# Three more x buffers and moved transposes in the first FFN of an eight-core macaron layer

## The chip, the cores and the metric

One Trainium2 chip, 8 cores. Each core works on one batch element (2048 tokens by 2048 features) with its own copy of all weights; nothing is exchanged between cores. The time of an execution is that of its slowest core, in device microseconds.

## What is computed

Cut to what matters, for one batch element `x` of 2048 x 2048:

```python
x = x + 0.5 * ffn(layernorm(x), W)
x = x + rglru_block(layernorm(x), Wl, Wr, conv, Wa, Wi, lam, Wo)   # width 2560
x = x + 0.5 * ffn(layernorm(x), W)

def ffn(x, W):
    alpha = max(mean(|W|), 1e-8);  w_q = clip(round(W / alpha), -1, 1)
    beta = max(rowmax(|x|) / 127, 1e-8);  x_q = clip(round(x / beta), -127, 127)
    return (x_q @ w_q.T) * alpha * beta
```

The change is in the first line alone, the first FFN, and in how its result is normalised for the second line.

## The kernel before, in words

Each engine has a program of its own, written out by hand in the order in which it executes; semaphores with counted values tie them together. Nothing is reordered by a planner: an instruction that waits holds all behind it on its engine, and on GpSimd and SyncE, which issue the DMAs, all transfers behind it.

The tokens are 16 tiles of 128. In the first FFN, tile j passes through these steps:

- **load** (GpSimd, `load_x`): 1 MB from `xN` into an x buffer, 8 KB a partition. There are five buffers (NX[0] = 5), tile j in buffer j % 5, so load j + 5 waits for the store of tile j and for its normalised copy (`zn_done`).
- **moments** (VectorE, `moments`): mean and variance. **rstd** and **center** (ScalarE): 1/sqrt(variance), and `y` = mean - x. `y` is a single buffer, so center of tile j waits for the quantise of tile j - 1.
- **largest** (VectorE, `largest`): max of |y|, and four small steps to the scale. **scale** (ScalarE): y times the scale. **quantise** (VectorE, `quantise`): rounds to `xq`, a single buffer too.
- **turn** (SyncE, `turn_xq`): a DMA transpose of `xq` to `xqT`. Tiles 0 to 2 are transposed by TensorE instead, during the start.
- **FFN** (TensorE, `ffn_half`): two halves (h = 0, 1) of 1024 output columns, each of 16 chunks c of two matmuls with 512 columns. A half ends in one of the PSUM tiles 0 to 2. Tile 3's first half is run after the three first tiles, whose order is by weight chunk (`first_tiles`).
- **evacuate** (VectorE, `evacuate`): adds the half to x in its buffer, with the row sum. After the second half comes **mean**, then the store to `s_x1` (GpSimd, `store_x`).
- **squares**, **normalise** (ScalarE): the second layer norm of the tile, to `zn`, a single buffer that also holds the scratch of squares; so squares of tile j waits for the transposes of tile j - 1.
- **flip** (TensorE, `flip_zn`): 16 transposes of `zn` into PSUM tile 3. **zn_out** (ScalarE): two copies from there to the z tiles, the input of the projections that follow.

TensorE's order before: `ffn_half(3, 0)`, flip 0, `ffn_half(3, 1)`, flip 1, `ffn_half(4, 0)`, flip 2, `ffn_half(4, 1)`, flip 3, then for each tile j from 5 both halves and flip j - 1. Flip 15 lies in the second projection (L949), which starts right after flip 14.

ScalarE's loop before, for j from 4: squares(j-1), rstd(j+2), center(j+2), normalise(j-1), scale(j+2), zn_out(j-1). VectorE's loop, for j from 5, which the change leaves as it is: evacuate(j-1, 1), mean(j-1), quantise(j+1), moments(j+2), evacuate(j, 0), largest(j+2). So moments of tile j + 2 stands behind the evacuation of the second half of tile j - 1. GpSimd's loop: store(j), load(j+5).

Ahead of this stage the weight (16 MB) streams in, its mean is formed (up to 69 us), and VectorE and ScalarE quantise it in 32 half chunks (`wqd` counts them, up to 116 us). The loads of x0 to x4 are issued in between. Lines: L502 load_x, L512 store_x, L525 the DMA transpose, L835 the FFN matmul, L904 flip, L1137 and L1138 rstd, L1145 center, L1151 scale, L1180 squares, L1184 to L1187 normalise, L1194 zn_out, L1236 weight quantise, L1447 moments, L1454 to L1458 largest, L1473 quantise, L1490 evacuate.

Of the kernel before, what the change touches and what calls it, by code (L numbers as in the profile page):

```python
# [16 lines left out]
D = 2048  # L17
# [1 line left out]
KD = D // 128  # L19
KH = H // 128  # L20
NTL = T // 128
NX = (5, 7)
C32 = float(np.float32(1.5 * 2.0 ** 23))
VBL, VBR, VBA, VBI, VCB, VLAM, VCW, VMS2, VMS1, VSP = 0, 20, 40, 60, 80, 100, 120, 200, 220, 240
NVEC = 200
# [227 lines left out]
def allocate(nc, E_, M, S):  # L253
    base = (nc.sbuf_base + 31) // 32 * 32

    def at(name, cols, dtype, kb):
        return nc.alloc_sbuf_tensor_at(name, [128, cols], dtype, offset=base + int(kb * 1024))
# [3 lines left out]
    M.wqh = [[at("wq%d_%d" % (h, c), 1024, F8, wq_kb(h, c)) for c in range(KD)] for h in range(2)]  # L261
    M.w4 = [[at("w4_%d_%d" % (g, i), 1024, F8, kb + i) for i in range(4)] for g, kb in enumerate((132, 136))]
    M.wt = [[at("wt%d_%d" % (g, i), 1024, F8, kb + i) for i in range(4)] for g, kb in enumerate((140, 144))]
    x1 = [at("x%d" % i, D, F32, 132 + 8 * i) for i in range(5)]
    y1 = at("y", D, F32, 180)
    xq1 = at("xq", D, F16, 196)
    M.zn = at("zn", D, F16, 200)
# [71 lines left out]
    def sems(name, n):  # L339
        return [sem("%s%d" % (name, i)) for i in range(n)]  # L340
# [14 lines left out]
    S.wqd = sem("wqd")  # L355
    S.wsa = sem("wsa")
    S.wq_st = sem("wq_st")
    S.x_in = sems("x_in", NX[1])
    S.x_st = sems("x_st", NX[1])
    S.last_st = sem("last_st")  # L360
    S.bn_done = sem("bn_done")
    S.bs_done = sem("bs_done")
# [91 lines left out]
def tok(M, what, j, k=1):  # L454
    return M.tok[what][:, j:j + k]
# [27 lines left out]
    return M.wf[c][:, half(h)]  # L483


def x_count(f, j):

    s = j % NX[f]
    earlier = len(range(s, NTL, NX[0])) if f == 1 and s < NX[0] else 0
    return 16 * (j // NX[f] + 1 + earlier)  # L490


def load_x(eng, M, S, f, j):
    src = M.xN if f == 0 else M.s_x2
    s = j % NX[f]
    if j >= NX[f]:
        eng.wait_ge(S.x_st[s], x_count(f, j - NX[f]))
        if f == 0:
            eng.wait_ge(S.zn_done, j - NX[f] + 1)
    if f == 1:  # L500
        wait_x2(eng, S, j)
    eng.dma_start(out=M.x[f][s][:], in_=src[rows(j), :]).then_inc(S.x_in[s], 16)  # L502


def store_x(eng, M, S, f, j):
    dst = M.s_x1 if f == 0 else M.OUT
    if f == 0:
        eng.wait_ge(S.ev_pair, ffn_done(j))
    else:
        eng.wait_ge(S.w_ev, max(wino_done(j // 2, p) for p in ((P7, P4) if j % 2 else (P2, P3))))  # L510
    s = j % NX[f]
    eng.dma_start(out=dst[rows(j), :], in_=M.x[f][s][:]).then_inc(S.x_st[s], 16)  # L512


def sync_program(sp, M, S):
# [113 lines left out]
            load_xs(n + 4)  # L629
    for j in range(4, NTL):  # L630
        turn_xq(1, j)
    s = 15 % NX[1]
    for k, (a, b) in enumerate(((1024, 2048), (0, 512), (512, 1024))):
        sp.wait_ge(S.w_ev, wino_done(NPAIR - 1, P4) + k - 1 if k else wino_done(NPAIR - 1, P7))
        sp.dma_start(out=M.OUT[rows(15), a:b], in_=M.x[1][s][:, a:b]).then_inc(S.last_st, 16)
# [14 lines left out]
def gpsimd_program(po, M, S):  # L650
# [12 lines left out]
        po.dma_start(out=M.w22[s % 3][:], in_=M.WP[weight_tile(s)][:, 3072:4096]).then_inc(S.w22_in[s % 3], 16)  # L663

    def add_bo(j):
        po.wait_ge(S.x_st[j % NX[0]], x_count(0, j))
        po.dma_start(out=M.s_x1[rows(j), :], in_=M.vbo.to_broadcast([128, D]),
                     accum_op=ALU.add).then_inc(S.bo_acc, 16)

# [17 lines left out]
    def load_w4(c):  # L687
        if c == 0:
            po.wait_ge(S.wq_st, 16 * 32)
            po.wait_ge(S.zn_done, NTL)  # L690
            po.wait_ge(S.x_st[0], x_count(0, 15))
            po.wait_ge(S.x_st[1], x_count(0, 11))
        if c >= 2:
            po.wait_ge(S.tw, 4 * (c - 1))
        for i, piece in enumerate((P1, B12, P2, P3)):
            po.dma_start(out=M.w4[c % 2][i][:],
                         in_=M.s_w8[piece][:, c * 1024:(c + 1) * 1024]).then_inc(S.w4_in[c % 2], 16)
# [4 lines left out]
            po.dma_start(out=M.s_w8[piece][:, c * 1024:(c + 1) * 1024],  # L702
                         in_=M.wt[c % 2][i][:]).then_inc(S.wt_st[c % 2], 16)

    for j in range(NTL):
        store_x(po, M, S, 0, j)
        if j + NX[0] < NTL:
            load_x(po, M, S, 0, j + NX[0])
        if j == 13:
            po.wait_ge(S.xq_turned, turned(0, 15))  # L710
            load_w21(0)
            load_w22(0)
            load_wv(1)
# [118 lines left out]
def tensor_program(pe, M, S):  # L832
# [17 lines left out]
    def ffn_half(j, h):  # L850
        pe.wait_ge(S.xq_turned, turned(0, j))
        pe.wait_ge(S.ev_pair, ffn_free(j, h))
        for c in range(KD):
            ffn_mm(j, h, c, 0)
            mm = ffn_mm(j, h, c, 1)
        mm.then_inc(S.mm_pair, 1)

    def wino_product(n, p):
        a, b, sums = M.xqT[1][2 * n % 4], M.xqT[1][(2 * n + 1) % 4], M.S[n % 2]
# [37 lines left out]
    def flip_zn(j):  # L897
        pe.wait_ge(S.zn_done, j + 1)
        if j == 0:
            pe.wait_ge(S.ev_pair, 4)  # L900
        else:
            pe.wait_ge(S.tz_cp, 2 * j)
        for c in range(KD):
            t = pe.transpose(M.ptr[3][:, c * 128:(c + 1) * 128], M.zn[:, c * 128:(c + 1) * 128],  # L904
                             M.ident[:])
            if c % 8 == 7:
                t.then_inc(S.tz_pe, 1)
# [13 lines left out]
        first_tiles(1, (j,), range(2))  # L921
    first_tiles(1, range(3), range(2, KD))
    for j in range(3, NTL):
        ffn_half(j, 0)
        if j == 3:
            flip_zn(0)
        if j == 4:
            flip_zn(2)
        ffn_half(j, 1)
        flip_zn(1 if j == 3 else j - 1)  # L930

    for n, (b, p) in enumerate(PROJ):
        if n == 0:
# [191 lines left out]
def scalar_program(a, M, S):  # L1125
# [14 lines left out]
    def center(f, j):  # L1140
        g = 16 * f + j
        a.wait_ge(S.bn_done, g + 1)
        if g >= 1:
            a.wait_ge(S.xq_done, g)
        a.activation(out=M.y[f][:], in_=M.x[f][j % NX[f]][:], func=AF.Identity, scale=-1.0,  # L1145
                     bias=mv(M, g, MEAN)).then_inc(S.y_done, 1)

    def scale(f, j):
# [5 lines left out]
    def spread(j):  # L1154

        a.wait_ge(S.tk_done, j // 4 + 1)
        a.wait_ge(S.x_in[j % NX[1]], x_count(1, j))
        if j:
            a.wait_ge(S.xq_done, 16 + j)
        a.activation(out=M.y[1][:], in_=M.x[1][j % NX[1]][:], func=AF.Identity, scale=tok(M, NS2, j),  # L1160
                     bias=tok(M, NB2, j)).then_inc(S.v_done, 1)

    def sum_abs(c):
# [10 lines left out]
    def squares(j):  # L1174
        a.wait_ge(S.mean_done, j + 1)
        if j == 0:
            a.wait_ge(S.wsa, 8)
        else:
            a.wait_ge(S.tz_pe, 2 * j)
        then(a.activation(out=M.zsc[:], in_=M.x[0][j % NX[0]][:], func=AF.Square, bias=l2(j, NEGM),  # L1180
                          accum_out=l2(j, SSQ)))

    def normalise(j):
        then(a.activation(out=l2(j, LN2), in_=l2(j, SSQ), func=AF.Ln, scale=1.0 / D, bias=misc(M, EPS)))  # L1184
        then(a.activation(out=l2(j, RS2), in_=l2(j, LN2), func=AF.Exp, scale=-0.5))
        then(a.activation(out=l2(j, NB), in_=l2(j, NEGM), func=AF.Identity, scale=l2(j, RS2)))
        a.activation(out=M.zn[:], in_=M.x[0][j % NX[0]][:], func=AF.Identity, scale=l2(j, RS2),  # L1187
                     bias=l2(j, NB)).then_inc(S.zn_done, 1)

    def zn_out(j):  # L1190
        for q in range(2):
            z = M.Z[q][j // 8][:].rearrange("p (c t) -> p c t", t=1024)
            a.wait_ge(S.tz_pe, 2 * j + q + 1)
            a.activation(out=z[:, :, rows(j % 8)],  # L1194
                         in_=M.ptr[3][:, half(q)].rearrange("p (c t) -> p c t", t=128),
                         func=AF.Copy).then_inc(S.tz_cp, 1)
# [232 lines left out]
def vector_program(v, M, S):  # L1429
# [584 lines left out]
```

## Time and profile before

| | us |
|---|---|
| median of 3 runs | 1920.09 (1916.69 to 1920.59) |
| profiled execution, its own time | 1915.9 |
| span of its slowest core (core 7) | 1914.3 |
| spans of the other cores | 1901.0 to 1912.8 |
| mean granted TensorE clock | 0.995 to 0.998 of full |

The profile is of core 7. Its span runs from the first to the last instruction; all start times below are counted from the span's start. A row of a timeline merges equal instructions that follow one another: start, duration in us, engine, line, operation, output and input, their number, and in brackets how long the engine had been idle before and what ended it. The ends of matmuls are modelled, so rows of TensorE overlap by some tenths of a microsecond; differences between starts are what the prediction counts with.

### The profile page before, as it was taken

What the parts mean: (1) busy time and instruction counts of PE and PEld (TensorE: products, weight loads), DVE (VectorE), ACT (ScalarE), POOL (GpSimd) and SP (SyncE); (2) the same over time, 40 slices, a digit from 0 to 9 for tenths busy, and PEclk for the clock granted to TensorE, in tenths of its full rate; (3) what the DMA queues carried; (4) which work ended last, traced back from release to release, by engine and by line L of the source; (5) the groups of instructions that cost most, each with busy time, mean ns of one, the idle gap of its engine ahead of it and who ended that gap; (6) DMA issues with size and microseconds to landing.
All of it is one profiled execution on the core that took longest, in us unless ns stands there. A gap on an engine that the chain in (4) does not pass through costs nothing.

```text
span 1914.3 us, 23907 instructions; the slowest of 8 cores (1901.0 to 1914.3 us)
## 1 busy us (share of the span) xinstructions
PE 1816.1 (95%) x8582; PEld 830.7 (43%) x8582; DVE 1166.0 (61%) x1352; ACT 795.5 (42%) x734; POOL 185.5 (10%) x320
## 2 busy tenths in 40 slices
PE   0598999999999999999999999999999999999998
PEld 0244444444444444434444444444444444444443
DVE  6665662543337777746665656656666656675554
ACT  4678775222223333334656565665661000001110
POOL 2000101032211111000000000000001000000000
PEclk9999999999999999999999999999999999999999
DMA  9656555479996776766554645445349667657763
GB/s 294 221 146 206 181 167 122 95 154 157 165 147 118 128 133 110 110 191 107 118 110 97 132 80 116 97 94 111 73 151 318 208 186 232 187 154 253 216 180 121
DMA packets 146245, 296.07 MB, mean 155 GB/s; under 512 B 70416, under 2 KB 74640, under 8 KB 133840
## 3 DMA queue, kind: packets, MB, share of 16 engines
q0 software_dynamic: 40160, 193.48, 44.6%
q1 hardware_dynamic: 105968, 101.05, 18.8%
q8 instruction: 70, 1.15, 0.3%
q14 instruction: 47, 0.39, 0.1%
HBM read 250.97 MB, written 113.25 MB: 190 GB/s over the span
## 4 chain that ended last, share of the span: by engine, by line
PE 84%; DMA 7%; DVE 4%; ACT 2%; issue 2%; POOL 1%; another core or an unknown queue 0%; SPq 0%; DVEq 0%; ACTq 0%; POOLq 0%
PE pp L1075 29%; PE pp L997 22%; PE pp L1090 13%; PE pp L884 9%; PE pp L835 9%; DMA wf<-WfT 3%; DMA gatB<-s_g 2%; PE pp L949 1%; DMA u<-s_u 1%; DVE uacc L1726 1%; DMA wr<-s_w 1%; PE pp L904 1%; DMA wgt<-WG 1%; DMA x<-xN 0%; DMA s_x<-x 0%
## 5 line engine op out<-in xcount | busy, mean ns | idle before, releaser
L835 PE MATMUL pp<-wq,xqT 128*128 128x512 fp8e4 x1024 | 226.8, 383 | 3.5 <-ACT wq L1236 2.9
L997 PE MATMUL pp<-tz,ws 128*128 128x512 f16 x912 | 204.9, 381 | 2.7 <-DVE pp L1703 2.7
L1075 PE MATMUL pp<-u,gs 128*128 128x512 bf16 x760 | 170.1, 379 | 2.8 <-DVE pp L1869 2.8
L1075 PE MATMUL pp<-u,wgt 128*128 128x512 bf16 x760 | 170.2, 379 | 0.0
L1075 PE MATMUL pp<-tu,gs 128*128 128x512 bf16 x760 | 170.2, 379 | 0.0
L835 PEld LDWEIGHTS pp<-wq,xqT 128*128 128x128 f16 x1024 | 100.3, 99 | 123.4 <-issue 8.4
L1090 PE MATMUL pp<-wo,gatB 128*128 128x512 bf16 x640 | 138.6, 379 | 1.4 <-DMA gatB<-s_g 1.4
L1090 PE MATMUL pp<-wo,gatA 128*128 128x512 bf16 x640 | 138.6, 379 | 0.0
L997 PEld LDWEIGHTS pp<-tz,ws 128*128 128x128 bf16 x912 | 89.6, 98 | 111.8 <-issue 5.4
L997 PE MATMUL pp<-z,wv 128*128 128x512 f16 x608 | 137.4, 379 | 0.0
L1573 DVE SCALAR_TENSOR_TENSOR z<-pp,tok,z 128x1024 f32<-128x1024 f32 (+1 forms) x57 | 71.9, 1264 | 78.8 <-PE pp L884 78.8
L1726 DVE SCALAR_TENSOR_TENSOR uacc<-rin,vecs,uacc 128x2045 f32<-128x2045 f32 (+1 forms) x40 | 93.9, 2348 | 37.8 <-ACT uacc L1316 35.7
L884 PE MATMUL pp<-wr,S 128*128 128x512 fp8e4 x512 | 113.3, 379 | 1.8 <-DMA wr<-s_w 1.8
L1075 PEld LDWEIGHTS pp<-u,gs 128*128 128x128 bf16 x760 | 74.3, 98 | 92.7 <-issue 3.2
L1075 PEld LDWEIGHTS pp<-u,wgt 128*128 128x128 bf16 x760 | 74.4, 98 | 89.6
L1075 PEld LDWEIGHTS pp<-tu,gs 128*128 128x128 bf16 x760 | 74.1, 98 | 90.1 <-issue 1.2
L1797 DVE TENSOR_TENSOR_SCAN gi<-ga,misc,gi 128x1024 f32<-128x1024 f32 x40 | 93.9, 2347 | 4.0 <-DVE gi L1791 4.0
L1090 PEld LDWEIGHTS pp<-wo,gatB 128*128 128x128 bf16 x640 | 62.6, 98 | 77.2 <-issue 1.9
L1090 PEld LDWEIGHTS pp<-wo,gatA 128*128 128x128 bf16 x640 | 62.6, 98 | 75.5
L1896 DVE TENSOR_TENSOR xs<-pp,xs 128x512 f32<-128x512 f32 x64 | 44.1, 689 | 76.8 <-PE pp L1090 76.7
L997 PEld LDWEIGHTS pp<-z,wv 128*128 128x128 bf16 x608 | 59.5, 98 | 71.7
L1160 ACT ACTIVATE yy<-z,tok,tok 128x2048 f32<-128x2048 f32 x16 | 33.5, 2094 | 136.6 <-DVE xqq L1475 126.3
(175 smaller groups left out, 2500.5 us busy)
## 6 DMA issues: line engine op xcount, KB each, us to landing
wgt<-WG POOLq DMA_DIRECT2D x20, 960.0 KB, 11.7
x<-xN POOLq DMA_DIRECT2D x16, 1024.0 KB, 6.9
wf<-WfT POOLq DMA_DIRECT2D x16, 1024.0 KB, 35.9
s_x<-x POOLq DMA_DIRECT2D x16, 1024.0 KB, 5.5
s_x<-vbo POOLq DMA_DIRECT2D x16, 1024.0 KB, 19.7
xs<-s_x SPq DMA_DIRECT2D x64, 256.0 KB, 4.9
s_x<-xs SPq DMA_DIRECT2D x64, 256.0 KB, 3.5
z<-s_x POOLq DMA_DIRECT2D x16, 1024.0 KB, 6.7
```

Source lines behind the costliest of these rows:

```text
L835: return pe.matmul(p[:, q * 512:(q + 1) * 512], M.xqT[0][j % len(M.xqT[0])][:, c * 128:(c + 1) * 128], M.wqh[h][c][:, q * 512:(q + 1) * 51 ...
L884: mm = pe.matmul(slot[:, q * 512:(q + 1) * 512], left[:, o + c * 128:o + (c + 1) * 128], M.wr[2 * p + c // 4][:, w:w + 512], start=(fresh ...
L904: t = pe.transpose(M.ptr[3][:, c * 128:(c + 1) * 128], M.zn[:, c * 128:(c + 1) * 128], M.ident[:])
L949: mm = pe.matmul(M.pr[n][:, q * 512:(q + 1) * 512], w, M.Z[k][p][:, o:o + 512], start=(i == 0), stop=(i == KD - 1))
L997: mm = pe.matmul(slot[:, q * 512:(q + 1) * 512], left[:, o + c * 128:o + (c + 1) * 128], right[:, m:m + 512], start=(fresh and c == 0), st ...
L1075: mm = pe.matmul(slot[:, k:k + 512], left[:, o + c * 128:o + (c + 1) * 128], right, start=(fresh and c == 0), stop=(c == 9), skip_group_ch ...
L1090: mm = pe.matmul(M.pq[wo_slot(n)][:, (n % 2) * 512:(n % 2 + 1) * 512], M.gat[tb // 8][c][:, (tb % 8) * 128:(tb % 8 + 1) * 128], w, start=( ...
L1160: a.activation(out=M.y[1][:], in_=M.x[1][j % NX[1]][:], func=AF.Identity, scale=tok(M, NS2, j), bias=tok(M, NB2, j)).then_inc(S.v_done, 1)
L1573: v.scalar_tensor_tensor(out, slot[:, cols], tok(M, SC2, 2 * n + j), out, ALU.mult, ALU.add).then_inc(S.w_ev, 1)
L1726: then(v.scalar_tensor_tensor(uacc[:, d:], rin[:, 0:T - d], vcol(VCW, 20 * (3 - d) + b), uacc[:, d:], ALU.mult, ALU.add))
L1797: v.tensor_tensor_scan(M.gi[kh][:], M.ga[:], M.gi[kh][:], misc(M, HL if kh else ZERO), ALU.mult, ALU.add).then_inc(S.g_scan, 1)
L1896: v.tensor_tensor(M.xs[n % NXS][:], M.pq[wo_slot(n)][:, (n % 2) * 512:(n % 2 + 1) * 512], M.xs[n % NXS][:], ALU.add).then_inc(S.wo_ev, 1)
```

## The change

- x buffers of the first FFN: 8 in place of 5. Tiles 0 to 7 have buffers 0 to 7; tiles 8 to 15 have buffers (j - 8) % 5. Buffers 5, 6 and 7 lie at 96, 104 and 112 KB, over weight chunks 11 to 14 and over the z tiles of tokens 1024 to 2047.
- Load 5 is issued once `wqd` is 29 (was: after store 0). Load 6 waits for the turn of tile 4, then stores 0 and 1 are issued, and load 7 waits for the turn of tile 5. From j = 2 on GpSimd issues store(j), and with j from 3 to 10 load(j+5) behind it.
- TensorE's flips stand inside the halves, behind the chunk that the table FLIPS gives: (tile, half, chunk): flip.
- ScalarE's order: tiles 5 to 7 are centred and scaled in one turn each with squares and normalise of tiles 1 to 3; then squares(j) goes with center(j+4) for j = 4 to 7, and with center(j+3) from j = 9 on. zn_out(8) waits for the stores of tiles 5, 6 and 7.
- VectorE: moments(5) and largest(5) stand ahead of evacuate(3, 0) and evacuate(3, 1). The loop is as it was.

The diff; left out are places where `j % NX[0]` only becomes `x_slot(0, j)`:

```diff
-NX = (5, 7)
+NX = (8, 7)
+FLIPS = {(3, 0, 15): 0, (4, 0, 15): 1, (5, 0, 10): 2, (6, 0, 8): 3, (6, 1, 15): 4, (7, 1, 12): 5,
+         (8, 1, 4): 6, (9, 1, 3): 7, (10, 0, 12): 8}
+FLIPS.update({(j, 1, 15): j - 1 for j in range(10, NTL)})
...
-    x1 = [at("x%d" % i, D, F32, 132 + 8 * i) for i in range(5)]
+    x1 = [at("x%d" % i, D, F32, kb) for i, kb in enumerate((132, 140, 148, 156, 164, 96, 104, 112))]
...
+def x_slot(f, j):
+    return j % 7 if f else j if j < 8 else (j - 8) % 5
...
+def x_before(f, j):
+    return j - NX[f] if f or j < 13 else j - 5
 def load_x(eng, M, S, f, j):
...
     if j >= NX[f]:
-        eng.wait_ge(S.x_st[s], x_count(f, j - NX[f]))
+        eng.wait_ge(S.x_st[s], x_count(f, x_before(f, j)))
         if f == 0:
-            eng.wait_ge(S.zn_done, j - NX[f] + 1)
+            eng.wait_ge(S.zn_done, x_before(f, j) + 1)
...
     load_x(po, M, S, 0, 4)
+    po.wait_ge(S.wqd, 29)
+    load_x(po, M, S, 0, 5)
     po.wait_ge(S.wqd, 2 * KD)
     load_wv(0)
...
-    for j in range(NTL):
+    po.wait_ge(S.xq_turned, turned(0, 4))
+    load_x(po, M, S, 0, 6)
+    store_x(po, M, S, 0, 0)
+    store_x(po, M, S, 0, 1)
+    po.wait_ge(S.xq_turned, turned(0, 5))
+    load_x(po, M, S, 0, 7)
+    for j in range(2, NTL):
         store_x(po, M, S, 0, j)
-        if j + NX[0] < NTL:
-            load_x(po, M, S, 0, j + NX[0])
+        if 3 <= j < 11:
+            load_x(po, M, S, 0, j + 5)
...
         for c in range(KD):
             ffn_mm(j, h, c, 0)
             mm = ffn_mm(j, h, c, 1)
-        mm.then_inc(S.mm_pair, 1)
+            if c == KD - 1:
+                mm.then_inc(S.mm_pair, 1)
+            if (j, h, c) in FLIPS:
+                flip_zn(FLIPS[j, h, c])
...
     for j in range(3, NTL):
-        ffn_half(j, 0)
-        if j == 3:
-            flip_zn(0)
-        if j == 4:
-            flip_zn(2)
-        ffn_half(j, 1)
-        flip_zn(1 if j == 3 else j - 1)
+        for h in range(2):
+            ffn_half(j, h)
...
     def zn_out(j):
+        if j == 8:
+            for i in (5, 6, 7):
+                a.wait_ge(S.x_st[i], x_count(0, i))
...
     zn_out(0)
-    squares(1)
-    normalise(1)
-    rstd(5)
-    center(0, 5)
-    zn_out(1)
-    squares(2)
-    scale(0, 5)
-    normalise(2)
-    zn_out(2)
-    for j in range(4, NTL):
-        squares(j - 1)
-        if j + 2 < NTL:
-            rstd(j + 2)
-            center(0, j + 2)
-        normalise(j - 1)
-        if j + 2 < NTL:
-            scale(0, j + 2)
-        zn_out(j - 1)
+    for j in range(5, 8):
+        rstd(j)
+        center(0, j)
+        squares(j - 4)
+        scale(0, j)
+        normalise(j - 4)
+        zn_out(j - 4)
+    for j in range(4, NTL - 1):
+        squares(j)
+        c = j + 4 if j < 8 else j + 3
+        if j != 8 and c < NTL:
+            rstd(c)
+            center(0, c)
+        normalise(j)
+        if j != 8 and c < NTL:
+            scale(0, c)
+        zn_out(j)
     squares(15)
     normalise(15)
...
     mean(2)
+    moments(0, 5)
     evacuate(3, 0)
-    moments(0, 5)
+    largest(0, 5)
     evacuate(3, 1)
     mean(3)
-    largest(0, 5)
     moments(0, 6)
     quantise(0, 5)
```

## Rows read from the trace of the kernel before

**Rows 1.** The page: span, chain that ended last, DMA issues of x

```profile
span 1914.3 us, 23907 instructions; the slowest of 8 cores (1901.0 to 1914.3 us)
...
PE 84%; DMA 7%; DVE 4%; ACT 2%; issue 2%; POOL 1%; another core or an unknown queue 0%; SPq 0%; DVEq 0%; ACTq 0%; POOLq 0%
...
x<-xN POOLq DMA_DIRECT2D x16, 1024.0 KB, 6.9
```

**Rows 2.** Timeline of TensorE through the first FFN

```profile
125.78 1.05 PE L904 MATMUL pp<-ident,zn 128*128 128x128 f16 x16 [0.64 <-ACT zn L1187]
...
150.87 1.86 PE L904 MATMUL pp<-ident,zn 128*128 128x128 f16 x16 [9.00 <-ACT zn L1187]
152.53 7.58 PE L835 MATMUL pp<-wq,xqT 128*128 128x512 fp8e4 x32
161.89 1.05 PE L904 MATMUL pp<-ident,zn 128*128 128x128 f16 x16 [1.78 <-ACT zn L1187]
...
191.30 1.06 PE L904 MATMUL pp<-ident,zn 128*128 128x128 f16 x16
192.19 13.98 PE L835 MATMUL pp<-wq,xqT 128*128 128x512 fp8e4 x64
206.00 1.06 PE L904 MATMUL pp<-ident,zn 128*128 128x128 f16 x16
...
324.55 7.07 PE L949 MATMUL pp<-z,wv 128*128 128x512 f16 x32
```

**Rows 3.** Stretches of one microsecond inside TensorE's longest gap (clock behind POOL)

```profile
145.00:146.00 1.00, 0.00 (x0) 0.00 (x0) 0.00 (x0) 0.85 (x3) 0.00 (x0) 1.00 1.03 434
...
147.00:148.00 1.00, 0.00 (x0) 0.00 (x0) 1.00 (x3) 0.91 (x3) 0.00 (x0) 0.50 0.76 320
```

**Rows 4.** Timeline of ScalarE: center, scale, zn_out, rstd, center

```profile
156.58 2.00 ACT L1145 ACTIVATE y<-x,sm 128x2048 f32<-128x2048 f32 x1
...
162.04 2.10 ACT L1151 ACTIVATE y<-y,misc,sm 128x2048 f32<-128x2048 f32 x1 [0.41 <-DVE sm L1458]
...
192.00 1.94 ACT L1194 ACTIVATE z<-pp 128x1024 f16<-128x1024 f16 x2 [0.33 <-PE pp L904]
...
197.28 0.29 ACT L1137 ACTIVATE sm<-sm,misc 128x1 f32<-128x1 f32 x1 [1.36 <-DVE sm L1449]
...
197.81 2.00 ACT L1145 ACTIVATE y<-x,sm 128x2048 f32<-128x2048 f32 x1
```

**Rows 5.** Timeline of VectorE: largest, evacuate, moments

```profile
158.68 2.29 DVE L1454 TENSOR_REDUCE sm<-y 128x1 f32<-128x2048 f32 x1 [6.92 <-ACT y L1145]
...
191.57 1.28 DVE L1490 SCALAR_TENSOR_TENSOR x<-pp,sm,x 128x1024 f32<-128x1024 f32 x1 [2.08 <-PE pp L835]
...
194.35 2.46 DVE L1447 BATCH_NORM_STATS2 bst<-x 128x6 f32<-128x512 f32 x4
```

**Rows 6.** Turns: SyncE's issues from tile 3 on; landings of turns 3, 4, 5

```profile
110.06 1.99 SPq L525 DMA_TRANSPOSE xqT<-xq  x1
...
122.59 179.92 SPq L525 DMA_TRANSPOSE xqT<-xq  x12
...
DMA to landing us min/median/max: 4.4/4.4/4.4
...
DMA to landing us min/median/max: 6.2/6.2/6.2
...
DMA to landing us min/median/max: 10.2/10.2/10.2
```

**Rows 7.** Landing of core 0's turn 5

```profile
DMA to landing us min/median/max: 12.7/12.7/12.7
```

**Rows 8.** Load 5 and store 1 (127.80, 128.33) landing; x0; load 9 alone

```profile
DMA to landing us min/median/max: 8.2/9.1/10.1
...
DMA to landing us min/median/max: 7.4/7.4/7.4
...
DMA to landing us min/median/max: 5.2/5.2/5.2
```

More of the change, by code:

```diff
@@ L357, in allocate @@
     S.wq_st = sem("wq_st")
-    S.x_in = sems("x_in", NX[1])
-    S.x_st = sems("x_st", NX[1])
+    S.x_in = sems("x_in", NX[0])
+    S.x_st = sems("x_st", NX[0])
     S.last_st = sem("last_st")
@@ L483, in wf_half @@
     return M.wf[c][:, half(h)]
+def x_slot(f, j):
+    return j % 7 if f else j if j < 8 else (j - 8) % 5
 def x_count(f, j):
-    s = j % NX[f]
-    earlier = len(range(s, NTL, NX[0])) if f == 1 and s < NX[0] else 0
-    return 16 * (j // NX[f] + 1 + earlier)
+    s = x_slot(f, j)
+    earlier = sum(x_slot(0, i) == s for i in range(NTL)) if f else 0
+    return 16 * (sum(x_slot(f, i) == s for i in range(j + 1)) + earlier)
+def x_before(f, j):
+    return j - NX[f] if f or j < 13 else j - 5
 def load_x(eng, M, S, f, j):
     src = M.xN if f == 0 else M.s_x2
-    s = j % NX[f]
+    s = x_slot(f, j)
     if j >= NX[f]:
-        eng.wait_ge(S.x_st[s], x_count(f, j - NX[f]))
+        eng.wait_ge(S.x_st[s], x_count(f, x_before(f, j)))
         if f == 0:
-            eng.wait_ge(S.zn_done, j - NX[f] + 1)
+            eng.wait_ge(S.zn_done, x_before(f, j) + 1)
     if f == 1:
@@ L510, in store_x @@
         eng.wait_ge(S.w_ev, max(wino_done(j // 2, p) for p in ((P7, P4) if j % 2 else (P2, P3))))
-    s = j % NX[f]
+    s = x_slot(f, j)
     eng.dma_start(out=dst[rows(j), :], in_=M.x[f][s][:]).then_inc(S.x_st[s], 16)
@@ L631, in sync_program @@
         turn_xq(1, j)
-    s = 15 % NX[1]
+    s = x_slot(1, 15)
     for k, (a, b) in enumerate(((1024, 2048), (0, 512), (512, 1024))):
@@ L665, in add_bo @@
     def add_bo(j):
-        po.wait_ge(S.x_st[j % NX[0]], x_count(0, j))
+        po.wait_ge(S.x_st[x_slot(0, j)], x_count(0, j))
         po.dma_start(out=M.s_x1[rows(j), :], in_=M.vbo.to_broadcast([128, D]),
@@ L690, in load_w4 @@
             po.wait_ge(S.zn_done, NTL)
-            po.wait_ge(S.x_st[0], x_count(0, 15))
-            po.wait_ge(S.x_st[1], x_count(0, 11))
+            po.wait_ge(S.x_st[0], x_count(0, 13))
+            po.wait_ge(S.x_st[1], x_count(0, 14))
         if c >= 2:
@@ L1144, in center @@
             a.wait_ge(S.xq_done, g)
-        a.activation(out=M.y[f][:], in_=M.x[f][j % NX[f]][:], func=AF.Identity, scale=-1.0,
+        a.activation(out=M.y[f][:], in_=M.x[f][x_slot(f, j)][:], func=AF.Identity, scale=-1.0,
                      bias=mv(M, g, MEAN)).then_inc(S.y_done, 1)
@@ L1156, in spread @@
         a.wait_ge(S.tk_done, j // 4 + 1)
-        a.wait_ge(S.x_in[j % NX[1]], x_count(1, j))
+        a.wait_ge(S.x_in[x_slot(1, j)], x_count(1, j))
         if j:
             a.wait_ge(S.xq_done, 16 + j)
-        a.activation(out=M.y[1][:], in_=M.x[1][j % NX[1]][:], func=AF.Identity, scale=tok(M, NS2, j),
+        a.activation(out=M.y[1][:], in_=M.x[1][x_slot(1, j)][:], func=AF.Identity, scale=tok(M, NS2, j),
                      bias=tok(M, NB2, j)).then_inc(S.v_done, 1)
@@ L1179, in squares @@
             a.wait_ge(S.tz_pe, 2 * j)
-        then(a.activation(out=M.zsc[:], in_=M.x[0][j % NX[0]][:], func=AF.Square, bias=l2(j, NEGM),
+        then(a.activation(out=M.zsc[:], in_=M.x[0][x_slot(0, j)][:], func=AF.Square, bias=l2(j, NEGM),
                           accum_out=l2(j, SSQ)))
@@ L1186, in normalise @@
         then(a.activation(out=l2(j, NB), in_=l2(j, NEGM), func=AF.Identity, scale=l2(j, RS2)))
-        a.activation(out=M.zn[:], in_=M.x[0][j % NX[0]][:], func=AF.Identity, scale=l2(j, RS2),
+        a.activation(out=M.zn[:], in_=M.x[0][x_slot(0, j)][:], func=AF.Identity, scale=l2(j, RS2),
                      bias=l2(j, NB)).then_inc(S.zn_done, 1)
     def zn_out(j):
+        if j == 8:
+            for i in (5, 6, 7):
+                a.wait_ge(S.x_st[i], x_count(0, i))
         for q in range(2):
@@ L1265, in left_out @@
         if e == 0:
-            a.wait_ge(S.x_st[4], x_count(0, 14))
+            a.wait_ge(S.x_st[4], x_count(0, 12))
         elif 4 <= e < 36:
@@ L1443, in moments @@
         g = 16 * f + j
-        s = j % NX[f]
+        s = x_slot(f, j)
         v.wait_ge(S.x_in[s], x_count(f, j))
@@ L1487, in evacuate @@
         v.wait_ge(S.mm_pair, ffn_seq(j, h) + 1)
-        x = M.x[0][j % NX[0]]
+        x = M.x[0][x_slot(0, j)]
         p = M.pp[ffn_bank(j, h)]
```

## The prediction

> **What bounds the kernel now.** I read the page first: the chain that ended last lies on TensorE for 84% [rows 1], so only TensorE's gaps, and the clock at which it runs, can give time. TensorE's timeline of the first FFN then shows where they are. Flip 0 waits 0.64 us, flip 2 waits 9.00 and flip 3 waits 1.78, all for ScalarE's zn; from 191.30 on each tile costs 14.70 (191.30 to 206.00) with no wait, up to L949 at 324.55 [rows 2]. So the stage has a fixed price: a tile's 64 matmuls take 206.00 - 192.19 = 13.81, that is 0.432 a chunk and 6.91 a half, and a flip 192.19 - 191.30 = 0.89 [rows 2]. From flip 0 at 125.78 to L949 there are 25 halves and 15 flips, 172.6 + 13.4 = 186.0, so with no wait L949 would start at 311.8. It starts at 324.55: 12.8 us are lost. The two large gaps are 10.8 of it. The slower clock is 1.3: in the long gap the granted clock is still full in 145 to 146 and at half, 1.2 GHz, in 147 to 148 [rows 3], and behind it flip 2 takes 1.86 for 1.05, and 32 matmuls 7.58 for the 7.07 of 324.55 [rows 2]. The rest is handover of some tenths a gap.
>
> The cause is x5: its load was issued at 127.8, behind the landing of store 0, and landed 8.2 later, at 136.0 [rows 8]; ScalarE's center of tile 5 stands ahead of squares(2) and holds it.
>
> **The change, part by part.** I follow TensorE, counting from start to start.
>
> *Load 5* moves up to about 111, when `wqd` reaches 29. Even with 8.8 us to landing, beyond the 8.2 of [rows 8], it is there at 120, before VectorE is free of mean(2) at 123.6. It now lies beside turn 3, issued at 110.06 and landing 4.4 later, at 114.5 [rows 6]. TensorE wants that turn at 118.1 (flip 0 at 125.78, less 0.64, less a half and its modelled tail). So 3.6 us of delay are free. Turn 5, with a load and a store beside it, took 10.2 here and 12.7 on core 0 [rows 6, 7]; so the cost of the load beside turn 3 lies between 0 and 118.1 to 122.8, or 4.7. I take 0, since here one transfer and not two is beside it and it is issued later than the transpose. Load 5 also passes load wv(0), which is wanted only at 324.55.
>
> *Chains.* Two chains of the old trace give every later wait. (a) From one flip to the next with a center between: 0.70 to zn_out (191.30 to 192.00), 5.28 to rstd less the 1.36 it idled, 0.15 for the result of squares, 0.53 to center, and from center to the next flip 161.89 - 156.58 = 5.31: 10.6 in all [rows 2, 4]. (b) From the end of a tile's second half to the flip whose ScalarE turn centers the tile three ahead of it: 191.30 to rstd at 197.28 (evacuation, quantise at about 193, moments from 194.35), then 0.53 and 5.31: 11.8 [rows 2, 4, 5]. (c) In the new turns of tiles 6 and 7 scale stands between squares and normalise: 0.70, zn_out 1.9, rstd 0.53, center to largest 158.68 - 156.58 = 2.10, largest to scale 162.04 - 158.68 = 3.36, scale 2.0, and the last 3.4 of the 5.31 (less 1.9 of center): 14.0 [rows 2, 4, 5].
>
> *Flips 0 and 1.* Flip 0 stays at 125.78. Half (3,1) from 126.67, half (4,0) from 133.6, flip 1 at 140.5. Its zn is ready: center(5) at 128.8, plus 2.10 + 3.36 + 2.0 + 3.4 = 139.7. The 9.0 us gap is gone, and with it the slow clock.
>
> *Flip 2* stands 11 chunks into tile 5: 0.89 + 6.91 + 4.75 = 12.55 behind flip 1, and chain (c) wants 14.0. Wait: 1.45; flip 2 at 154.5.
>
> *Turn 5 and load 7.* Turn 4 lands at 122.59 + 6.2 = 128.8 [rows 6]; load 6 then takes 8.2 with stores behind it [rows 8], to 137.0; moments(6) (2.8) and quantise(5) with the issue (1.4) take 4.2, so turn 5 is issued at 141.2. TensorE wants it at 148.3. Unhindered it takes 4.4 to 6.2 and costs nothing; at 10.2 or 12.7 it would cost 3.1 or 5.6. Stores 0 and 1 have about landed by then, so I take 6.2: 147.4. That releases load 7.
>
> *Flip 3* stands 0.89 + 2.16 + 6.91 + 3.89 = 13.85 behind flip 2, chain (c) gives 14.0: 0.15. But the chain holds only if moments(7) starts 0.3 before flip 2, at 154.2 (flip plus 2.6, less the 2.93 from moments to rstd, 194.35 to 197.28 [rows 4, 5]). Load 7 issued at 147.5 lands between 5.2, alone, and 8.2, with a store behind; x0, with many transfers issued right behind it, took 7.4 [rows 8]. I take 7.4: 154.9, 0.7 late. Wait: 0.9 (0.15 to 1.7).
>
> *Turn 6*, issued at about 152.7, has load 7, stores 2 to 4 and loads 8 and 9 beside it. At core 0's 12.7 [rows 7] it lands at 165.4, TensorE wants it at 164.4. That 1.0 would come just ahead of flip 3's wait and in its place, so I add nothing.
>
> *Flips 4 and 5.* Flip 4 stands 0.89 + 3.02 + 6.91 = 10.8 behind flip 3, chain (a) needs 10.6. Flip 5 stands 13.4 behind flip 4, and 12.5 of tile 7 plus flip 4's 0.9 behind the end of tile 6: (b) needs 11.8. No wait, cover of 0.2 and 1.6.
>
> *Flip 6* is the first new large wait. In ScalarE's turn of squares(6) stands center(10), and moments(10) stands in VectorE behind evacuate(7, 1): the chain starts at the end of tile 7 and takes 11.8. The table puts flip 6 five chunks into (8,1): 6.91 + 2.16 = 9.07 behind that end. Wait: 2.75. *Flip 7* is the same with center(11), four chunks into (9,1): 8.64. Wait: 3.2. *Flip 8* has no center in its turn: none. *Flip 9* stands 0.89 + 1.30 + 6.91 = 9.1 behind flip 8 and chain (a), with center(12), needs 10.6: 1.5. Behind each flip TensorE stands in order, so nothing overtakes it. From flip 10 on, the order is the old one: 13.8 of cover for 11.8.
>
> *The remaining edits* cost nothing: zn_out(8) waits for stores that were issued some 35 us before it; load 13 waits for zn 8, with 10 us to spare; weight loads behind store 13 keep the distance they had, and work behind L949 hangs on TensorE and moves with it.
>
> **Sum.** Waits in the new stage: 1.45 + 0.9 + 2.75 + 3.2 + 1.5 = 9.8. L949 starts at 311.8 + 9.8 = 321.6, 2.95 earlier. The new gaps could bring the clock down again: the price would be up to 1.3 each. I take 0, since the 1.78 gap left flip 3 at 1.05 [rows 2] and the clock held past 145 with TensorE idle since 141.9 [rows 3]. The span goes from 1914.3 to 1911.4, the execution's 1915.9 to 1913.0; on the median of the runs shown, 1920.09, which is 4.2 above the profiled one, 1917.1.
>
> **Rivals.** *No new waits:* the evacuation, moments and center of tiles 10 and 11 come early enough that flips 6, 7 and 9 find their zn. Then 12.8 less 0 to 2.4 is gained: 1907.3 to 1909.7. For it speaks that the places of flips 3, 4 and 5 fit chains (a) and (c) to some tenths; against it, that moments(10) cannot pass evacuate(7, 1). 7%.
>
> *Load 7 shares with all behind it* (the other side). Every us that x7 lands after 154.2 is a us of TensorE. Without that wait the change gives 3.75, so the point is 157.9, or 10.4 behind issue. Two transfers issued together were both down in 10.6 (128.33 + 10.1 - 127.80 [rows 8]), 5.3 each. If load 7 shares evenly with store 2, store 3 and load 8, it comes down with the third of them, at 15.9: 163.4, a wait of 9.2, and the kernel is 5.5 slower: 1925.6. x0's 7.4 speaks against it. 9%. By the Trainium skill (DMA: Bandwidth & Descriptors, "Queues, rings and completion order") descriptors of one ring are consumed in its order and each DMA engine goes round between rings, so what GpSimd queued behind load 7 would not hold it back; x0's 7.4 agrees, the 8.2 against 5.2 of a pair does so only in part. By that rule alone x7 would take 5.2 and the sum be 0.75 lower.
>
> *A turn is late:* turn 3 at 12.7 costs 4.7, turn 5 at 12.7 costs 5.6. One of them alone puts the kernel 1.8 to 2.7 above before: 1921.9 to 1922.8. 7%.
>
> **Numbers.** The forecast has 77%: 1917.1, own range 1915.9 (x7 and turns early, 0.75, and some tenths of the chains) to 1920 (turn 5 at 10.2, or x7 at 8.8 and one clock loss of 1.3). A measurement of this kernel can tell about 0.2%, 3.8 us, from no change: faster means below 1916.3. The forecast lies 0.9 to the wrong side of that, and 3 runs of before spread over 3.9, so about a third of the forecast's chance falls to faster, and all of the first rival: 0.33. Slower takes the second rival and little else: 0.10. The rest is same: 0.57. The range 1912.5 to 1921.5 leaves out the first rival and the larger part of the two last.
>
> **What would show it.** L949 starting at 321.6; in TensorE's timeline flips with waits of about 1.4 (flip 2, at 154.5), 1 (flip 3), 2.7 (flip 6), 3.2 (flip 7) and 1.5 (flip 9), each released by zn, and no gap of 9; flip 2 at 1.05. moments(10) starting some 3 us behind the end of tile 7. I am wrong if flips 6 and 7 do not wait, if half (3,0), (5,0) or (6,0) waits for a transpose, or if moments(7) starts after 157.9.

## The result, and the profile after

The changed kernel is slower by half a per cent: the ratio of its time to before is 1.0052 (95% interval 1.004 to 1.0065), and the medians of six executions each are 1928.49 against 1919.37. Forecast was 1917.1, with a range of 1912.5 to 1921.5. Executions in which the cores of one die were slowed down, as happens with every kernel here, are left out of every ratio, and of the times given below for e8.

The page of the changed kernel, now of core 4, answers to [rows 1]: the span is 12.9 longer, and turns (`xqT`) are 2% of the chain that ended last.

```profile
span 1927.2 us, 23907 instructions; the slowest of 8 cores (1909.4 to 1927.2 us)
...
PE 86%; DMA 6%; DVE 4%; ACT 2%; issue 1%; POOL 0%; another core or an unknown queue 0%; SPq 0%; DVEq 0%; ACTq 0%; POOLq 0%
PE pp L1096 29%; PE pp L1018 22%; PE pp L1111 14%; PE pp L910 10%; PE pp L858 8%; DMA wf<-WfT 2%; DMA xqT<-xq 2%; PE pp L970 1%; DVE uacc L1749 1%; PE pp L930 1%; DMA u<-s_u 1%; DMA wgt<-WG 1%; ACT y L1166 0%; DVE x L1513 0%; ACT zn L1208 0%
```

The timeline of TensorE on core 4 answers to [rows 2]:

```profile
118.90 7.07 PE L858 MATMUL pp<-wq,xqT 128*128 128x512 fp8e4 x32 [0.69 <-DMA xqT<-xq]
125.80 1.06 PE L930 MATMUL pp<-ident,zn 128*128 128x128 f16 x16
...
140.51 1.06 PE L930 MATMUL pp<-ident,zn 128*128 128x128 f16 x16
...
154.43 1.05 PE L930 MATMUL pp<-ident,zn 128*128 128x128 f16 x16 [1.21 <-ACT zn L1208]
...
184.99 6.83 PE L858 MATMUL pp<-wq,xqT 128*128 128x512 fp8e4 x18 [20.44 <-DMA xqT<-xq]
...
229.90 1.05 PE L930 MATMUL pp<-ident,zn 128*128 128x128 f16 x16 [2.59 <-ACT zn L1208]
...
247.35 1.05 PE L930 MATMUL pp<-ident,zn 128*128 128x128 f16 x16 [3.02 <-ACT zn L1208]
...
271.33 1.05 PE L930 MATMUL pp<-ident,zn 128*128 128x128 f16 x16 [1.35 <-ACT zn L1208]
...
345.75 7.07 PE L970 MATMUL pp<-z,wv 128*128 128x512 f16 x32
```

Flips 0, 1 and 2 stand within 0.1 us of where the prediction put them, and flips 2, 6, 7 and 9 wait 1.21, 2.59, 3.02 and 1.35, released by zn, as forecast. What was not forecast is the row at 184.99: half (6,0) waits 20.4 us for turn 6. GpSimd's issues on the same core are, in order, load 7, stores 2 and 3, load 8, store 4 and load 9, and later store 5 and load 10. They come first; the turn's own row with its landing follows:

```profile
146.80 0.53 POOL L517 DMA_DIRECT2D x<-xN  x1 [16.57 <-DMA xqT<-xq]
147.33 1.05 POOL L527 DMA_DIRECT2D s_x<-x  x2
148.41 0.53 POOL L517 DMA_DIRECT2D x<-xN  x1
150.69 0.53 POOL L527 DMA_DIRECT2D s_x<-x  x1 [1.75 <-DVE x L1513]
151.28 1.36 POOL L517 DMA_DIRECT2D x<-xN  x1
166.51 0.53 POOL L527 DMA_DIRECT2D s_x<-x  x1 [13.86 <-DVE x L1513]
167.47 0.53 POOL L517 DMA_DIRECT2D x<-xN  x1 [0.42 <-issue]
```

```profile
L540 SPq DMA_TRANSPOSE xqT<-xq x1: 15063/15063/15063, 152.7 to 152.7; - x1
DMA to landing us min/median/max: 32.1/32.1/32.1
```

Turn 6 is issued at 152.7, behind six transfers of 1 MB, all still in flight. Issuing it alone holds SyncE for 15 us (2.0 for turn 3 in [rows 6]), and it lands after 32.1, at 184.7. Load 7 itself landed after 6.6, sooner than I took. Stretches of two microseconds on core 4 (behind POOL: granted clock, share of the DMA engines, GB/s):

```profile
162.00:164.00 2.00, 2.00 (x11) 0.92 (x10) 0.59 (x3) 1.05 (x1) 0.00 (x0) 1.00 1.03 386
168.00:170.00 2.00, 0.00 (x0) 0.00 (x0) 0.00 (x0) 0.10 (x1) 0.00 (x0) 0.50 1.19 286
172.00:174.00 2.00, 0.00 (x0) 0.00 (x0) 0.00 (x0) 0.00 (x0) 0.00 (x0) 0.50 1.48 44
182.00:184.00 2.00, 0.00 (x0) 0.00 (x0) 0.00 (x0) 0.00 (x0) 0.00 (x0) 0.50 0.80 279
```

At 163 the DMA engines move 386 GB/s, nearly all of it for GpSimd. The last of the six, load 9, is down at 170.9; behind it the engines show full, mostly of the turn, and next to nothing moves. The clock has fallen to half meanwhile. Why the turn is slow while the six are in flight shows in the packets, the pieces in which a DMA engine moves data. Here are both queues from 160 to 168 on core 4 (packets, MB, share of the DMA engines; `q0` is GpSimd's, `q1` SyncE's), and behind them SyncE's queue from 141.9 to 146.5, in which turn 5 ran alone:

```profile
q0 software_dynamic: 376, 2.73, 93.3%
q1 hardware_dynamic: 376, 0.10, 6.4%
...
q1 hardware_dynamic: 2080, 0.52, 60.3%
```

A turn is 2080 packets of some 256 bytes. Beside GpSimd's transfers it gets one of them moved for each of GpSimd's packets of 7.3 KB, so it has most of its packets left when those transfers are down. Over the eight cores:

| core | 0 | 1 | 2 | 3 | 4 | 5 | 6 | 7 |
|---|---|---|---|---|---|---|---|---|
| turn 5, us to landing | 4.3 | 4.3 | 4.3 | 4.3 | 4.3 | 4.3 | 4.2 | 4.3 |
| turn 6, us to landing | 22.8 | 17.0 | 20.4 | 16.1 | 32.1 | 16.8 | 17.0 | 17.9 |
| flip 0 to first projection, before | 196.7 | 197.7 | 198.1 | 198.7 | 195.9 | 197.5 | 197.2 | 198.8 |
| the same, after | 211.4 | 207.1 | 207.1 | 203.8 | 220.0 | 203.7 | 203.6 | 204.8 |

The last two rows are the measure used from here on, the stage: it leaves out how early the weights came, which differs by some 3 us from core to core. With no wait it would be 186.0. Store 5 and load 10 are issued 13.8 and 14.8 us behind turn 6 on every core. On cores 1, 3, 5, 6 and 7 the turn lands within 1.5 us of load 9; on cores 0, 2 and 4 it lands 5.0, 3.4 and 13.9 behind it.

### The profile page after: what moved, and what is told of

The parts are those of the page before. It is cut to its first block, busy times and chain, and to the rows that moved or that the text cites. A ratio compares the mean times of both kernels' runs of the same rounds, so it can differ in the third digit from the quotient of the medians.

```text
span 1927.2 us, 23907 instructions; the slowest of 8 cores (1909.4 to 1927.2 us)
## 1 busy us (share of the span) xinstructions
PE 1818.5 (94%) x8582; PEld 829.8 (43%) x8582; DVE 1166.9 (61%) x1352; ACT 794.8 (41%) x734; POOL 185.0 (10%) x320
## 4 chain that ended last, share of the span: by engine, by line
PE 86%; DMA 6%; DVE 4%; ACT 2%; issue 1%; POOL 0%; another core or an unknown queue 0%; SPq 0%; DVEq 0%; ACTq 0%; POOLq 0%
PE pp L1096 29%; PE pp L1018 22%; PE pp L1111 14%; PE pp L910 10%; PE pp L858 8%; DMA wf<-WfT 2%; DMA xqT<-xq 2%; PE pp L970 1%; DVE uacc L1749 1%; PE pp L930 1%; DMA u<-s_u 1%; DMA wgt<-WG 1%; ACT y L1166 0%; DVE x L1513 0%; ACT zn L1208 0%
## 6 DMA issues: line engine op xcount, KB each, us to landing
s_x<-vbo POOLq DMA_DIRECT2D x16, 1024.0 KB, 14.8
```

## The experiments

Theory A: a turn is starved by what GpSimd has in flight beside it. Theory B: the misplaced flips and their clock losses carry the loss. All kernels are the changed one with the lines shown. In the short form used here L, S and T stand for load_x, store_x and a wait for a turn in GpSimd's program, each with its tile, from turn 5 on. The changed kernel has `T5 L7 S2 S3 L8 S4 L9 S5 L10 ...`.

**Hold everything behind turn 6** (e1)

```diff
+T5 L7 T6 L8 S2 S3 L9 S4 S5 L10 ...
```

> GpSimd holds every transfer behind load 7 until turn 6 has landed (order then load 8, store 2, store 3, load 9, store 4). Theory A (turn 6 is starved by what GpSimd has in flight): turn 6 lands 4 to 7 us after its issue on every core instead of 16 to 32, TensorE waits for no transpose in tile 6, and the first projection starts on core 7 at about 322 instead of 330.5; the waits of flips 2, 6, 7 and 9 stay at 1.2, 2.6, 3.0 and 1.35. Time 1916 to 1919, 9 to 12 below the changed kernel, ratio to before 0.998 to 1.000. Theory B (the misplaced flips and the clock they cost carry the loss, and time saved at turn 6 only comes back as longer waits of flips): flip 3 and the later flips wait longer by what turn 6 gives back, time 1924 or more, ratio above 1.002.

Measured: ratio 1.0099 (1.0066 to 1.0132), worse than the change. Turn 6 landed in 4.2 to 4.4 on every core, as theory A says, but turn 7 now took 17.0 to 35.5. The waits of TensorE on core 2 (total, times, longest):

```profile
PE pp L864 <- DMA xqT<-xq: 23.2, 1, 23.2
PE pp L936 <- ACT zn L1214: 8.8, 5, 3.0
```

The crowd had moved by one turn: L8, S2, S3, L9 and S4 were issued ahead of turn 7 (on core 2 the first two were down by then), with S5 and L10 right beside it. The forecast of 1916 to 1919 missed, since it looked at turn 6 alone; what it said of turn 6 came. Theory B's longer flips did not appear (8.8 in five waits, on core 7 of the changed kernel 8.8 too).

**Hold only the stores, or only the loads** (e2, e3)

```diff
+T5 L7 L8 L9 T6 S2 S3 S4 S5 L10 ...      (e2)
+T5 L7 S2 S3 S4 T6 L8 L9 S5 L10 ...      (e3)
```

> Beside turn 6 only loads 7, 8 and 9 (issued together at about 147), stores 2, 3 and 4 behind turn 6. Theory A with the amount of traffic deciding: 3 MB are down about 11 us behind the issue, so turn 6 (issued at 152.7) lands about 10 to 12 us later, 163 to 165, no wait or up to 1 us; time within 2 us of e1. Theory A with loads as the culprit: turn 6 as late as in the changed kernel (over 15 us), time above 1924. Theory B: 1924 or more whatever turn 6 does.

> Beside turn 6 load 7 and stores 2, 3 and 4, loads 8 and 9 behind turn 6. If the amount decides, 4 MB give turn 6 12 to 14 us and TensorE a wait of 1 to 3; load 8 is then issued at about 166, moments(8) starts some 3 us late, time 1919 to 1923. If stores are the culprit, turn 6 takes over 15 us and the time is near the changed kernel's, 1926 to 1929; if loads are, turn 6 takes under 9. Theory B: 1924 or more whatever turn 6 does.

Measured: e2 1.001 (0.9996 to 1.0024), e3 0.9996 (0.9983 to 1.0008). Turn 6 took 6.5 to 10.5 behind three loads and 9.9 to 12.8 behind a load and three stores; turn 7 took 11.8 to 15.5 and 11.8 to 17.7. Turn 6 came below the 10 to 12 and the 12 to 14 expected, and e3, with a median of 1915.9, below its 1919 to 1923. So neither loads nor stores alone are the culprit, and a time over 1924, theory B's, came from neither.

**Only the flips moved** (e4)

```diff
+FLIPS = {(3, 0, 15): 0, (4, 0, 15): 1, (5, 0, 14): 2, (6, 0, 13): 3, (7, 0, 4): 4, (8, 0, 2): 5,
+         (8, 1, 12): 6, (9, 1, 12): 7, (10, 0, 15): 8, (11, 0, 10): 9, (12, 0, 2): 10}
+FLIPS.update({(j, 1, 15): j - 1 for j in range(12, NTL)})
```

> The changed kernel with flips 2 to 10 put where chains (a), (b) and (c) have their zn ready; transfers as in the changed kernel. Theory A: turn 6 is as late as before (16 to 32 us to landing, TensorE waits 4 to 20), the waits of flips 6, 7 and 9 and their clock losses (7 waiting, 1.5 to 3 clock) are gone: 1918 to 1922, still no faster than before by more than 0.1%. Theory B: the whole loss is gone, 1916 or less.

Measured: 1.0031 (1.0017 to 1.0046), less lost than in the change, though the two intervals still touch. No flip waits but flip 0 (0.6). Turn 6 still took 15.8 to 31.6. On core 1 all waits that the profile groups are turns:

```profile
PE pp L858 <- DMA xqT<-xq: 20.9, 3, 18.4
```

**Two or three transfers between turns** (e5), **with the flips of e4** (e6), **and load 5 behind turn 3** (e7)

```diff
+T5 L7 L8 T6 S2 L9 T7 S3 S4 L10 T8 S5 L11 T9 S6 L12 T10 S7 S8 L13 ...
```

> The changed kernel with its own flip table, but GpSimd never leaves more than two or three transfers in front of a turn: turn 5, loads 7 and 8; turn 6, store 2 and load 9; turn 7, stores 3 and 4, load 10; turn 8, store 5, load 11; turn 9, store 6, load 12; turn 10, store 7. Theory A (a turn is starved by what GpSimd has in flight, and e1 only moved the crowd from turn 6 to turn 7): turns 6 to 9 land within 10 us on every core, no wait for a transpose over 1 us, flips 2, 6, 7 and 9 wait their 1.2, 2.6, 3.0, 1.35; time 1915 to 1918, ratio to before 0.998 to 0.9995. Rival (holding transfers back costs what it saves, in late x tiles): moments wait for loads, time 1919 or more.

> e5 with the flip table of e4. Theory A, two separate losses: both gone, the first projection starts 9 to 11 us earlier than in before on core 7 (about 314), time 1908 to 1911, ratio 0.995. Rival (the flips' gain in e4 was only time hidden behind the late turn): time within 3 us of e5.

> e6 with load 5 held until turn 3 has landed. Turn 3 back at 4.4 to landing (7 to 9 with load 5 beside it); the wait of 0 to 1.2 us ahead of half (3,0) on cores 0, 2 and 4 is gone. 0 to 1 us below e6; if load 5 is late for moments(5) instead, 0 to 2 above.

| | ratio to before (95%) | turns 6 to 9, us | flip 0 to first projection |
|---|---|---|---|
| e5 | 1.0004 (0.9989 to 1.0019) | 4.2 to 7.9 | 195.0 to 196.7 |
| e6 | 0.9944 (0.9924 to 0.9963) | 4.2 to 8.1 | 186.1 to 186.6 |
| e7 | 0.9942 (0.9923 to 0.9962) | 4.2 to 8.4 | 186.1 to 190.6 |

e5 is the kernel that I had forecast, without the starved turn. Its timeline of TensorE on core 4, the slowest:

```profile
151.84 1.05 PE L946 MATMUL pp<-ident,zn 128*128 128x128 f16 x16 [1.22 <-ACT zn L1224]
...
204.03 1.05 PE L946 MATMUL pp<-ident,zn 128*128 128x128 f16 x16 [2.59 <-ACT zn L1224]
...
221.48 1.05 PE L946 MATMUL pp<-ident,zn 128*128 128x128 f16 x16 [3.02 <-ACT zn L1224]
...
245.46 1.05 PE L946 MATMUL pp<-ident,zn 128*128 128x128 f16 x16 [1.35 <-ACT zn L1224]
```

The forecast for the stage was 186.0 + 9.8 = 195.8, e5 has 196.7 on seven cores and 195.0 on core 3, and the time is that of before within what can be told. e6 moves nothing but the flips against e5 and takes out 10 us in the stage and 0.6%, or some 11.5 us, in the time. Its median, 1903.75, is lower than the 1908 to 1911 expected. The two losses are separate, and the rival of e6 (within 3 of e5) is out. e6 is 0.56% below before: a version that beats both kernels. Its profile on core 7, its slowest, has in the whole stage only this wait:

```profile
PE pp L874 <- DMA xqT<-xq: 0.7, 2, 0.4
```

e7 puts turn 3 back to 4.4 to 4.6 (6.8 to 9.5 with load 5 beside it in e6), and the time does not change; the 190 in its stage are cores 3 and 5, with a wait of 2.3 and 2.5 for a later turn.

**A crowd put beside another turn** (e8, d1 to d5, and a load behind). On the base of e7, stores are held and released by store 6, which falls at the issue of turn 8. In these kernels the turn is read, from one profiled execution each, and not the time:

```diff
+... T7 S3 S4 L10 S5 S6 T8 L11 ...        (d1)
+... T7 S3 S4 L10 S6 S5 T8 L11 ...        (d2)
+... T7 S3 L10 S6 S4 S5 T8 L11 ...        (d3)
+... T7 L10 S6 S3 S4 S5 T8 L11 ...        (d4)
+... T6 L9 T7 S6 S2 S3 S4 S5 T8 L10 L11   (d5)
+... T7 L10 S6 S3 S4 S5 L11 T9 ...        (e8: L11 waits for the landing of S3)
+... S6 (wait for its landing) L11 T8 ... (d1 with a load behind)
```

> e7, but stores 3, 4 and 5 are held and issued together with store 6, at about 180, right when turn 8 is issued, with load 11 behind them. Theory A: turn 8, which lands within 10 in e7, now takes 12 to 25, whatever tile it is, and TensorE waits for it by 0 to 10 us on some cores; 2 to 10 us above e7. Rival (turn 6 was slow in the changed kernel for something particular to that moment, not for the crowd): turn 8 under 10, time as e7.

> e7 with one 1 MB store (tile 6) issued about 1.5 us ahead of turn 8; all else finished before. Starvation by amount (theory A): turn 8 in 5 to 8 us (e7: 4.2 to 4.3), no wait of TensorE. Rival (any neighbour at the moment of issue already starves a turn): over 12.

> Two stores (6, 5) around the issue of turn 8. Theory A: 8 to 13 us, as turn 5 of the kernel before (6.4 to 12.7 with a load and a store). TensorE wants turn 8 about 12 us behind its issue: wait 0 to 1.

> Three stores (6, 4, 5) around the issue of turn 8. Theory A, in proportion: 10 to 16 us; if it is a threshold (the turn does not move until GpSimd's transfers have drained) about 3.3 us for each MB and then more than the bare 4.3: 14 to 20. Wait 1 to 8.

> Four stores (6, 3, 4, 5) around the issue of turn 8, load 11 held back until turn 8 has landed (in e8 it came 8 us later and turn 8 took 18 to 28). In proportion: 13 to 18 us; threshold: as e8, over 18. Wait 3 to 15.

> Five stores (6, 2, 3, 4, 5) around the issue of turn 8, and nothing issued behind them until it has landed (loads 10 and 11 wait). If the amount in flight decides: the step from four (13.3 to 15.3) goes on with 2.5 to 3.5 us for the MB, 16 to 19, about the same on all cores, and not the 18 to 28 of e8. If five transfers are past a threshold of their own: as e8, most cores over 22. (Load 10 comes late for tile 10 here, which costs time of its own and is not what is measured.)

> One store (6) beside turn 8, as in d1 (8.1 to 9.7), and load 11 issued as soon as that store has landed, some 8 us later, as load 11 in e8. If a transfer that comes in while a turn is in flight is the poison: turn 8 goes over 13. If it matters only together with many: 8 to 10, since the turn is nearly down by then.

The third column says when the last of the transfers named in the first is down (load 11 apart), counted from the issue of turn 8.

| in flight at the issue of turn 8, or issued right with it | turn 8, us to landing, eight cores | last of them down | longest wait of TensorE for a turn |
|---|---|---|---|
| the end of load 10 (e7) | 4.2 to 4.3 | 0 to 1.2 | 2.5 (another turn) |
| the end of load 10, stores 5 and 6 (d1) | 8.1 to 9.7 | 6.1 to 7.2 | 1.1 |
| the same, with store 5 issued behind store 6 (d2) | 8.6 to 9.7 | 5.8 to 7.3 | 1.4 (another turn; 1.2 for turn 8) |
| three stores (d3) | 11.2 to 11.5 | 8.6 to 8.8 | 3.0 |
| four stores (d4) | 13.3 to 15.3 | 11.8 to 13.8 | 6.7 |
| five stores (d5) | 15.9 to 16.8 | 14.4 to 15.5 | 8.3 |
| as d4, load 11 issued 8 us behind (e8) | 17.6 to 28.3 | 14.1 to 18.6 | 19.8 |
| as d1, load 11 issued 6 to 8 us behind | 6.9 to 9.7 | 5.1 to 7.3 | 1.2 |

The turn of d5 on core 0 and that of e8 on core 3, duration of the issue in ns and landing:

```profile
L540 SPq DMA_TRANSPOSE xqT<-xq x1: 13130/13130/13130, 182.6 to 182.6; - x1
DMA to landing us min/median/max: 16.2/16.2/16.2
```

```profile
L540 SPq DMA_TRANSPOSE xqT<-xq x1: 11685/11685/11685, 180.4 to 180.4; - x1
DMA to landing us min/median/max: 28.3/28.3/28.3
```

Turn 8, which no one had touched, becomes slow when the crowd is put beside it, so nothing particular to tile 6 is at work. d1 was meant to have one store beside the turn, 5 to 8 us, and missed: store 5 and load 10, issued 10 us earlier, were still coming down, so its crowd is that of d2. From there each further store adds 1.6 to 3.3 us in the mean over the cores, and the cores agree to 2 us. In d1 to d5 the turn lands 0.8 to 3.6 us behind the last transfer that was in flight at its issue or issued within 2 us of it: its price is the time which that pile still needs, and then the packets that it has left.

e8 took 1926.1 and 1923.7, 20 above e7 where 2 to 10 were expected, and its waits reach 19.8 where 10 was the most. d4 and e8 differ only in when load 11 is issued, and that adds 2 to 14 us on the same core and spreads the cores. With d1's small crowd the same load adds nothing, but it came only 1 to 2 us before the turn was down, and in e8 5 us and more before d4's turn was: whether the number of neighbours or the time left decides is not shown. This fits the changed kernel, where store 5 and load 10 are issued while turn 6 is held. But it is not shown why core 4 fell to 32 and core 7, with its turn issued and its store released at the same moments, got by with 17.9, nor what holds the DMA engines at 44 GB/s then.

## Why the prediction was wrong

- **The step that failed** is "Turn 6": "At core 0's 12.7 [rows 7] it lands at 165.4, TensorE wants it at 164.4", and "so I add nothing". I had listed its neighbours (load 7, stores 2 to 4, loads 8 and 9), and then took for six of them, issued ahead of the turn, the worst price seen with two issued behind it. Measured: 16.1 to 32.1. TensorE waited 4.4 to 20.4, the clock fell on top, and the slowest core of the profiled execution became the one with the longest turn (core 4). In e5, with that crowd dispersed and nothing else changed, the stage comes to 196.7 against the forecast's 195.8.
- **What could have been read:** in the trace of before, turn 6 has load 8 and store 4 in front of it on core 7. Store 4 lands at 172.2, the turn at 174.2:

```profile
L512 POOL DMA_DIRECT2D s_x<-x x1: 537/537/537, 163.7 to 163.7; - x1
DMA to landing us min/median/max: 8.5/8.5/8.5
...
L525 SPq DMA_TRANSPOSE xqT<-xq x1: 6020/6020/6020, 165.7 to 165.7; - x1
DMA to landing us min/median/max: 8.5/8.5/8.5
```

Counting turn 6 of the changed kernel like that, from the last of its six neighbours, accounts for five of the eight cores (16 to 18 us, a wait of 4 to 6); the rest of cores 0, 2 and 4 no row of before shows.
- **The rival on the other side** looked at the wrong queue member: load 7 landed in 6.6 and held nobody; the same crowd fell on the turn. The third rival named late turns, but turns 3 and 5 at 12.7, not turn 6.
- **Flips:** right in place and size. 1.45, 2.75, 3.2 and 1.5 were forecast, 1.2, 2.6, 3.0 and 1.35 came. Flip 3's 0.9 did not appear. In the changed kernel the turn stood in front of it, but e5, where no turn is late, has no such wait either: load 7 was down at 153.4, ahead of the 154.2 that it had to meet, where 154.9 was forecast. e4 and e6 show that the other waits were real losses: once the turns are in time, taking them away brings 1.0004 (e5) to 0.9944 (e6).
- **Clock:** I took 0 to 1.3 a gap and counted 0. With the flips' 8.2 taken off, e5's 196.7 leaves 2.5 above 186.0. On seven cores the granted clock falls to half (1.2 GHz) once, for 3 to 4 us, behind the wait of flip 6 or 7; on core 3 it stays full, and its stage is 195.0. So the fall cost 1.7, and 0.8 is handover. In the changed kernel core 4 is at half from 167 to 190, in and behind turn 6's gap, and again from 249 to 252, behind flip 7. Core 4 of e5 first, then core 3 (clock behind POOL):

```profile
223.00:226.00 3.00, 3.00 (x9) 1.03 (x7) 0.00 (x0) 3.00 (x4) 0.00 (x0) 0.50 0.37 137
...
223.00:226.00 3.00, 3.00 (x18) 1.35 (x16) 0.00 (x0) 3.00 (x3) 0.00 (x0) 1.00 0.63 224
```

- **Load 5:** the cost beside turn 3 was bounded by 0 and 4.7; TensorE waited 0 to 1.5 (turn 3 at 6.9 to 9.4), and e7 shows that it is worth nothing in the time. That the load is issued later than the transpose was no ground for 0: the two neighbours of the old turn 5 were issued later too, 0.9 and 1.4 us on core 7, and it took 10.2.
- **The page on DMA:** by the Trainium skill (DMA: Bandwidth & Descriptors, "Queues, rings and completion order") each DMA engine goes round between the rings it has work for, a packet at a time. Load 7's 6.6 agrees with the order within a ring. For the turn the trace agrees too, as the 376 packets against 376 show. Equal turns are not equal bytes: the turn's packets are small, and I had not put that rule to it.

## What to carry to other kernels

A transfer's price is read at the neighbours it will have, counted by what is still in flight when it is issued and not by when that was issued: two in the old trace were not the price of six. When loads are made independent of stores, ask what will be released together and which small, urgent transfer then stands beside it; space the releases on that transfer's landing, and check the next one too, since a held crowd only moves. And place work that waits on another engine by the chain that feeds it: here three chains of rows gave the waits to 0.25 us, and moving nine flips was worth 0.6%, where the three buffers with paced loads had given nothing that can be told.

## What the runs showed of the hardware that was not expected

A DMA transpose of 2080 packets of 256 bytes takes 4.3 us alone. Beside another queue's 1 MB transfers it moved one packet for each of theirs (376 and 376 in 8 us), so it landed 0.8 to 3.6 us behind the last of them: 8.1 to 9.7 us with two, 15.9 to 16.8 with five. The transpose beside five held its own issuing engine for most of that (13.1 of 16.2 us). When more was issued before it had landed it took up to 28 (e8) and 35 (e1). In that state the DMA engines can show full and move next to nothing (44 GB/s at 173 on core 4 of the changed kernel), and ordinary transfers beside the transpose suffer too: load 10, issued at 167.5 on core 4, took 18.7 against the 5.2 of one alone in [rows 8].
